# A selective-scan and mixture-of-experts kernel: three accumulating DMAs, casts on ScalarE, carried states in column 0, two scans in one

**Trace summary.** How to read it: one execution, slowest core, us unless ns; L and a number is a source line. 1 busy time by engine, 2 the same in 40 slices (tenths; PEclk the granted TensorE clock), 3 DMA queues, 4 the chain that set the end, 5 groups by cost and what they waited for, 6 DMA issues and landing times.

```text
span 1161.0 us, 14206 instructions
## 1 busy us (share of the span) xinstructions
PE 1057.2 (91%) x4386; PEld 621.4 (54%) x4386; DVE 825.9 (71%) x1139; ACT 687.1 (59%) x1321; POOL 674.9 (58%) x328
## 2 busy tenths in 40 slices
PE   9988699989989989999998996877999999999995
PEld 3333244435435435334443542423698898999895
DVE  5499899999999999999999999999441111111111
ACT  2677568758857856865874783554454444444440
POOL 6666665656676677677667667767334334333333
PEclk9999999899989989999988987888999999999998
DMA  2232523523452362254254335366179888888872
GB/s 57 71 103 81 148 90 108 130 93 110 127 145 80 111 161 92 97 143 136 77 157 125 99 102 144 111 183 173 38 194 203 198 209 187 196 195 208 190 178 21
DMA packets 102044, 153.07 MB, mean 132 GB/s; under 512 B 11106, under 2 KB 82226, under 8 KB 101968
## 3 DMA queue, kind: packets, MB, share of 16 engines
q1 hardware_dynamic: 84976, 127.58, 37.5%
q0 software_dynamic: 16992, 24.58, 11.3%
HBM read 126.03 MB, written 18.21 MB: 124 GB/s over the span
## 4 chain that ended last, share of the span: by engine, by line
PE 32%; issue 31%; POOL 20%; DVE 11%; ACT 4%; DMA 1%; POOLq 0%; DVEq 0%; SPq 0%; ACTq 0%
PE hp L1320 13%; POOL hc L632 12%; PE yp L1340 8%; DVE dbu L1593 5%; DVE hst L1576 5%; PE work L1340 5%; POOL lists L607 4%; PE y_ps L1193 2%; POOL h_all L600 2%; PE tr L1298 2%; ACT decay_ps L907 1%; PE work L1152 1%; DMA du<-sp_one 1%; PE work L1106 1%; PE work L1105 1%
## 5 line engine op out<-in xcount | busy, mean ns | idle before, releaser
L632 POOL TENSOR_TENSOR hc<-hst,c_bc 128x1536 f32<-128x1536 f32 x126 | 433.0, 3436 | 231.9 <-DVE dbu L1593 228.0
L1193 PE MATMUL y_ps<-hc,ident 128*128 128x512 f32 x756 | 392.9, 661 | 76.4 <-POOL hc L632 76.3
L907 ACT ACTIVATE decay_ps<-delta,a_neg 128x512 f32<-128x512 f32 x384 | 258.0, 687 | 183.3 <-DVE hst L1576 182.4
L1193 PEld LDWEIGHTS y_ps<-hc,ident 128*128 128x128 f32 x756 | 149.3, 207 | 280.9 <-issue 172.7
L1576 DVE TENSOR_TENSOR_SCAN hst<-decay_ps,h_last,dbu 128x512 f32<-128x512 f32 x192 | 232.7, 1267 | 4.3 <-ACT decay_ps L907 2.0
L1576 DVE TENSOR_TENSOR_SCAN hst<-decay_ps,dbu 128x512 f32<-128x512 f32 x192 | 220.9, 1205 | 5.8 <-ACT decay_ps L907 3.7
L662 POOL DMA_INDIRECT out<-ys,token x72 | 111.9, 1554 | 192.6 <-DMA out<-ys,token 69.4
L1593 DVE TENSOR_TENSOR dbu<-du,b_bc 128x1536 f32<-128x1536 f32 x128 | 222.8, 1741 | 0.3 <-DVE du L1434 0.2
L1025 ACT ACTIVATE xp<-tr,affine 64x256 f32<-64x256 f32 (+3 forms) x160 | 77.5, 536 | 138.0 <-PE tr L1298 137.5
L1320 PE MATMUL hp<-xp,w_sb 64*128 64x256 f32 (+1 forms) x1440 | 151.2, 361 | 0.0
L1320 PEld LDWEIGHTS hp<-xp,w_sb 64*128 64x128 f32 x1440 | 125.5, 187 | 19.3 <-issue 7.9
(11 more groups left out here) (228 smaller groups left out, 1004.3 us busy)
## 6 DMA issues: line engine op xcount, KB each, us to landing
b_bc<-b_scratch SPq DMA_DIRECT2D x64, 512.0 KB, 4.4
c_bc<-c_scratch SPq DMA_DIRECT2D x64, 512.0 KB, 5.3
w_sb<-w SPq DMA_DIRECT2D x40, 576.0 KB, 5.5
w_sb<-w SPq DMA_DIRECT2D x40, 288.0 KB, 4.0
w_sb<-w SPq DMA_DIRECT2D x40, 192.0 KB, 4.0
xt<-lists SPq DMA_DIRECT2D x32, 197.0 KB, 4.8
du<-sp_one POOLq DMA_DIRECT2D x7, 768.0 KB, 6.2
delta<-du POOLq DMA_DIRECT2D x7, 768.0 KB, 6.0
```

Source lines behind the costliest of these rows:

```text
L632: nc.gpsimd.tensor_tensor(hc[:, n % HS, :, :], hst[:, n % 2, :, :], c_bc[:, (n // CG) % 2, n % CG:n % CG + 1, :].broadcast_to([P, MT, CH]) ...
L907: nc.scalar.activation(decay_ps[:, m, :], delta[:, s, m, :], ACT.Exp, scale=a_neg[:, m, n:n + 1]).then_inc(decay_ready, 1)
L1193: mm = nc.tensor.matmul(y_ps[:, m, :], ident[:, :], hc[:, n % HS, m, :], start=False, stop=(n == N - 1))
```

**Starting point.**

| what | value |
|---|---|
| time, median of 3 runs | 1165.87 us (1165.54 to 1166.14) |
| the profiled execution's own time | 1162.8 us |
| its span | 1161.0 us |
| TensorE busy | 1057.2 us (91%) |
| VectorE busy | 825.9 us (71%) |
| ScalarE busy | 687.1 us (59%) |
| GpSimd busy | 674.9 us (58%) |
| mean granted TensorE clock | 0.951 |

**Task.**

```python
xn = layernorm(layernorm(h)); xin, res = split(xn @ in_proj_w.T)       # 384 channels each
xin = silu(causal_conv4(xin) + conv_b)
dt, Bm, Cm = split(xin @ x_proj_w.T, [48, 64])                         # 16 states
delta = softplus(dt @ dt_proj_w.T + dt_proj_b)
h_t = exp(delta_t * A) * h_(t-1) + delta_t * B_t * xin_t               # per channel and state
y_t = sum_n(h_t * C_t) + xin_t * D;  out = (y * silu(res)) @ out_proj_w.T
# then: top 2 of 8 experts, weights = softmax over the two, silu(x @ w1) @ w2
```

**Patch.** Softplus' sum is made by three accumulating DMAs into delta (of e, of the correction and of ln) in place of two and a sum on VectorE, and du is made at step 15 in place of 14. Casts and the weights of the router go to ScalarE. In odd chunks, from state 3 on, the carried state enters as column 0 of dbu (decay x h_last + du x B, made for all 16 states at once on GpSimd, copied by ScalarE) and the scan starts from zero; the decay's column 0 is then zero in tile 1, so that tiles 0 and 1 are one scan of 1024 columns, in even chunks for all states. The scatters go one to a step, pieces of the chunk ahead and behind move by a step, and two tiles of the first chunk's convolution are made on VectorE.

```diff
+CARRIED_FROM = 3
+
+
+SCATTERS = {n: n for n in range(2 * TPC)}
...
+def joined(c, n):
+
+    return c % 2 == 0 or n >= CARRIED_FROM
...
-            def add_terms(c):
+            def add_term(c, term):
 
                 s = c % 2
-                pool.wait_ge(minus_done, c)
+                ready, src = ((exp_done, du[:, s, :, :]), (minus_done, sp_one[:, :, :]), (ln_done, sp_ln[:, :, :]))[term]
+                pool.wait_ge(ready, c)
+                if c > 1 or term > 0:
+                    pool.wait_ge(terms_added, 16 * (3 * (c - 1) + term))
                 settle(pool, passed)
-                nc.gpsimd.dma_start(du[:, s, :, :], sp_one[:, :, :], accum_op=ALU.add).then_inc(corrected, 16)
-
-            def add_correction(c):
-
-                s = c % 2
-                pool.wait_ge(corrected, 16 * c)
+                nc.gpsimd.dma_start(delta[:, s, :, :], src, accum_op=ALU.add).then_inc(terms_added, 16)
+
+            def first_decays(c):
+
+                pool.wait_ge(a_ready, 1)
+                pool.wait_ge(terms_added, 48 * c)
                 settle(pool, passed)
-                nc.gpsimd.dma_start(delta[:, s, :, :], du[:, s, :, :], accum_op=ALU.add)\
-                    .then_inc(correction_added, 16)
+                nc.gpsimd.tensor_tensor(decay0[:, :, :], a_neg[:, :, :],
+                                        delta[:, c % 2, :, 0:1].broadcast_to([P, MT, N]), ALU.mult)\
+                    .then_inc(decay0_step, 1)
+
+            def first_column(c):
+
+                k = c // 2
+                pool.wait_ge(du_ready, c + 1)
+                pool.wait_ge(b0_loaded, 16 * (k + 1))
+                settle(pool, passed)
+                nc.gpsimd.tensor_tensor(dbu0[:, :, :], du[:, c % 2, :, 0:1].broadcast_to([P, MT, N]),
+                                        b0[:, :, :].broadcast_to([P, MT, N]), ALU.mult)
+                pool.wait_ge(decay0_exp, k + 1)
+                pool.wait_ge(last_saved, (k + 1) * N + 2)
+                nc.gpsimd.tensor_tensor(decay0[:, :, :], decay0[:, :, :], h_last[:, :, :], ALU.mult)\
+                    .then_inc(carry_step, 1)
+                pool.wait_ge(carry_step, k + 1)
+                if k > 0:
+                    pool.wait_ge(carried, k * (N - CARRIED_FROM))
+                nc.gpsimd.tensor_tensor(carry[:, :, :], decay0[:, :, :], dbu0[:, :, :], ALU.add)\
+                    .then_inc(carry_ready, 1)
...
                     if c > 1:
-                        for k in (LAST_SCATTERS if c == NCH - 1 else SCATTERS).get(n, ()):
-                            scatter(c - 2, k)
+                        if n in SCATTERS:
+                            scatter(c - 2, SCATTERS[n])
                     if c + 1 < NCH:
-                        if n == 11:
-                            add_terms(c + 1)
-                        if n == 12:
-                            add_correction(c + 1)
+                        if n in (9, 11, 12):
+                            add_term(c + 1, (9, 11, 12).index(n))
+                        if s == 0 and n == 13:
+                            first_decays(c + 1)
+                        if s == 0 and n == 15:
+                            first_column(c + 1)
...
             def router_exp(c):
+                s = c % 2
                 act.wait_ge(soft_step, 2 * c + 2)
                 nc.scalar.activation(col[:, 1, :], col[:, 0, :], ACT.Exp).then_inc(prob_exp, 1)
+                act.wait_ge(top_step, 2 * c + 2)
+                nc.scalar.activation(row[:, s, :, ROW_E:ROW_E + 2], top_i[:, :, 0:2], ACT.Copy).then_inc(experts_cast, 1)
+                nc.scalar.activation(row[:, s, :, ROW_ID:ROW_ID + 1].bitcast(I32),
+                                     token_no[:, bass.ds(c * TPC, TPC)].unsqueeze(2), ACT.Copy)
+                act.wait_ge(prob_exp, 3 * c + 1)
+                nc.scalar.activation(col[:, 2, :], col[:, 1, :], ACT.Ln, bias=1.0).then_inc(prob_exp, 1)
+                act.wait_ge(prob_exp, 3 * c + 2)
+                nc.scalar.activation(row[:, s, :, ROW_W], col[:, 2, :], ACT.Exp, scale=-1.0).then_inc(prob_exp, 1)
...
-                act.wait_ge(delta_ready, c + 1)
                 if c == 0:
+                    act.wait_ge(delta_ready, 1)
                     act.wait_ge(gates_taken, 2)
+                else:
+                    act.wait_ge(terms_added, 48 * c)
+                    settle(act, passed)
                 for n in range(N):
                     for m in range(MT):
                         i = (c * N + n) * MT + m
 
                         act.wait_ge(scanned, i + 1)
-                        nc.scalar.activation(decay_ps[:, m, :], delta[:, s, m, :], ACT.Exp,
+                        t = 1 if m == 1 and joined(c, n) else 0
+                        if m == 1 and (c, n) in [(0, 0)] + [(k, CARRIED_FROM) for k in range(1, NCH, 2)]:
+                            nc.scalar.activation(decay_ps[:, m, 0:1], a_neg[:, m, n:n + 1], ACT.Copy, scale=0.0)
+                        nc.scalar.activation(decay_ps[:, m, t:CH], delta[:, s, m, t:CH], ACT.Exp,
                                              scale=a_neg[:, m, n:n + 1]).then_inc(decay_ready, 1)
+                    if s == 1 and joined(c, n + 1) and n + 1 < N:
+                        if n + 1 == CARRIED_FROM:
+                            act.wait_ge(carry_ready, c // 2 + 1)
+                        nc.scalar.activation(dbu[:, (n + 1) % 2, :, 0:1], carry[:, :, n + 1:n + 2], ACT.Copy)\
+                            .then_inc(carried, 1)
...
                         if n == 6:
                             gres_out(c + 1, 0)
+                            rows_out(c + 1)
                         if n == 7:
-                            rows_out(c + 1)
+                            gres_out(c + 1, 1)
                         if n == 8:
-                            gres_out(c + 1, 1)
-                        if n == 9:
                             relu_out(c + 1, 0)
                             relu_out(c + 1, 1)
-                        if n == 10:
+                        if n == 9:
                             relu_out(c + 1, 2)
                             softplus_exp(c + 1)
+                    if begun and n == 10:
+                        post_norm_out(c - 1, 0)
+                        post_norm_out(c - 1, 1)
+                    if more:
+                        if n == 10:
                             softplus_one(c + 1)
                         if n == 11:
                             softplus_minus(c + 1)
-                    if begun and n == 11:
-                        post_norm_out(c - 1, 0)
-                        post_norm_out(c - 1, 1)
-                    if begun and n == 13:
-                        router_exp(c - 1)
...
+                    if s == 0 and n == 15:
+                        act.wait_ge(decay0_step, c // 2 + 1)
+                        nc.scalar.activation(decay0[:, :, :], decay0[:, :, :], ACT.Exp).then_inc(decay0_exp, 1)
...
-            for m in range(MT):
-                convolve(0, m)
+            convolve(0, MT - 1)
...
+            def first_convolution(m):
+
+                k, uses = pre_use(0, f"IN{m}")
+                dve.wait_ge(freed[k], uses + 2)
+                if m == 0:
+                    dve.wait_ge(halo_ready, 1)
+                acc = u_sb[:, 0, m, :]
+                for tap in range(TAPS):
+                    src, weight = xin[:, m, tap:tap + CH], conv_w[:, m, tap:tap + 1]
+                    if tap == 0:
+                        step = nc.vector.tensor_scalar(acc, src, weight, None, ALU.mult)
+                    else:
+                        dve.wait_ge(first_conv, TAPS * m + tap)
+                        step = nc.vector.scalar_tensor_tensor(acc, src, weight, acc, ALU.mult, ALU.add)
+                    step.then_inc(first_conv, 1)
...
             def softplus_end(c):
                 s = c % 2
-                dve.wait_ge(ln_done, c)
-                dve.wait_ge(correction_added, 16 * c)
-                nc.vector.tensor_tensor(delta[:, s, :, :], delta[:, s, :, :], sp_ln[:, :, :], ALU.add)\
-                    .then_inc(delta_ready, 1)
                 dve.wait_ge(silu_done, 2 * c + 1)
-                dve.wait_ge(delta_ready, c + 1)
+                dve.wait_ge(terms_added, 48 * c)
+                settle(dve, passed)
                 nc.vector.tensor_tensor(du[:, s, :, :], delta[:, s, :, :], u_sb[:, s, :, :], ALU.mult)\
                     .then_inc(du_ready, 1)
...
             def choose(c):
 
                 s = c % 2
-                t = top_step
-                dve.wait_ge(t, 5 * c + 2)
-                nc.vector.tensor_copy(row[:, s, :, ROW_E:ROW_E + 2], top_i[:, :, 0:2])
-                nc.vector.tensor_copy(row[:, s, :, ROW_ID:ROW_ID + 1].bitcast(I32),
-                                      token_no[:, bass.ds(c * TPC, TPC)].unsqueeze(2)).then_inc(t, 1)
-                dve.wait_ge(t, 5 * c + 3)
+                dve.wait_ge(experts_cast, c + 1)
...
```

(140 more changed lines are left out.)

**Forecast.** VectorE was taken to bound the scan stage. Gains of 43 us, less 12 us for ScalarE and some 3 us for TensorE, made net 28 us off 1165.9: 1138 us, 8 times in 10 between 1123 and 1153.

**Effect.** The edit hardly moved the run time (-0.34%).

| | before | after |
|---|---|---|
| time, median of 20 runs each | 1164.78 us | 1160.61 us |
| ratio, 95% interval | | 0.9966 (0.9954 to 0.9977) |
| profiled execution, its own time and span | 1162.8, 1161.0 us | 1159.84, 1158.1 us |
| VectorE busy | 825.9 us | 831.3 us |
| GpSimd busy | 674.9 us | 745.0 us |

A forecast was written before the change was run, and what follows sets the result against it.

The forecast's parts named there:

- the list of what comes back: Losses set against the 43 us of gains: 12 us for waits on ScalarE in seven chunks, some 3 us for TensorE.
- the reading that VectorE bounds the stage: Scan stage: VectorE is busy 92.06 of 95 us, in order; one step costs it three scans and one dbu product.
- The sum into delta leaves VectorE, and the wait for its DMA with it: Scan stage, seven chunks: the sum's 12.3 us and 6.2 us of idling for the DMA go, no new wait: 18.5 us.
- Scans without h_last: Thirteen steps of four odd chunks lose the operand, 0.18 us in each of 52 steps: 9.4 us gained.
- Joining two scans saves a start-up in 115 steps: Scan stage: one start-up, estimated at 0.05 us, saved in each of 115 steps, about 6 us gained.
- ScalarE late behind the silus, and a second such place: Joined scans await two decays: wait after silus grows about 1 us, row-squares, gate and rows_out step joins it; 12 us lost.
- Casts and the router's weights leave VectorE: Two casts, the sum with one and the reciprocal leave VectorE: about 4 us gained.
- Two tiles of the first convolution on VectorE: Ahead of the scans, eight of TensorE's 24 convolution matmuls stay, the others run on VectorE: about 5 us of start-up gained.
- TensorE delays the gate: Scan stage: TensorE, little less busy than VectorE at 87.52 us, gives back some 3 us by delaying the gate.

**Why the prediction was wrong.**

The prediction was 1138 us, 28 us less than before, with a range of 1123 to 1153; measured were 1160.61 us against 1164.78, 4 us less. The direction held and the size did not.

**The main cause: a scatter of rows, issued by GpSimd behind each of eight states, starts inside VectorE's product dbu and is held by it; this makes the hc product on GpSimd late, and the late hc holds the next dbu.** The change had spread the eight scatters of a chunk, before in clusters of one to three, one behind each of states 0 to 7. The step that failed is the list of what comes back: it had terms for ScalarE's lateness and for TensorE, and none for GpSimd. Behind it stands the reading that VectorE bounds the stage, a step costing it three scans and one product, as if these had lengths of their own. In the trace after, scatters took 2193 ns on average (1155 before) and the dbu products 1965 to 1995 ns (1740 before); a held step lasts 5.98 us and an undisturbed one 5.15.

This part of the change costs as much by itself: with the scatters alone spread, the kernel of before took 1186.15 us against 1163.12, 23 us more. With hc cut from 3.44 to 3.02 us in the changed kernel, so that a scatter starts before the product, no product behind a scatter was held in chunks 2 to 7, and the kernel took 1135.67 us against 1163.76 of before. The holds behind scatters make 25 us: chunks 2 to 6 and the last lasted 96.0, 96.3, 95.7, 96.7, 95.7 and 92.6 us, and with the short hc 92.1, 92.0, 91.5, 92.4, 91.4 and 88.4. Chunk 0, which has no scatters, gave 0.8 more.

Putting the scatters back in their clusters took the changed kernel to 1151.4 us, and putting them where VectorE has other work to 1148.72, not all of the way. In the clusters a late hc held another two-input product, of 128x64 elements, for 2.6 to 2.8 us in place of 0.23 at the end of each of chunks 2 to 6. With the sum into delta and its wait gone, those places had less room than before.

For hc against dbu this agrees with the Trainium skill, SBUF — State Buffer, § SBUF: two separate sides: VectorE and GpSimd take one pair of ports in turn, and a VectorE instruction with two SBUF inputs fully blocks against a GpSimd operation that reads SBUF. The trace of the kernel of before with the scatters alone spread has it in one pair of numbers: a scatter that started 0.26 us into the gate, which has one input in PSUM, took 1.08 us, and one that started 0.22 us into dbu took 2.44. By the same section of the Trainium skill whichever starts first keeps the pair for the whole instruction. For the scatter's issue the measurement differs, and it decides: with the short hc an issue that started 0.14 us ahead of dbu took 1.00 us, and dbu started beside it and took 1.73.

The other terms, each as the prediction put it and as it was measured:

- *The sum into delta leaves VectorE, and the wait for its DMA with it: 18.5 us.* Right, as long as the scatters keep away. The last two steps of a chunk went from 16.33 to 14.00 us (chunk 4), and by 2.0 to 3.2 us in each of seven chunks, 17.7 us together, although three DMAs now run one after the other. With the scatters back in their clusters these two steps of chunk 4 last 16.57 us, and the gain is gone.
- *Scans without h_last: 9.4 us.* The mechanism was right, the size a little too large: in chunk 1, which has no scatters, undisturbed steps fell from 5.32 to 5.15 us, but steps that something else bounds, as those of states 5 and 6, did not. Over four odd chunks it makes some 7 us.
- *Joining two scans saves a start-up in 115 steps: 6 us.* Wrong. An undisturbed step lasts 5.15 us joined and not joined. A pair and a single last 3.32 us until the product starts, three scans 3.37, but then the joined scan starts 1.82 us after the product started and the plain one 1.76. With the joined scan split and nothing else changed, the kernel whose scatters lie beside VectorE's other work took 1142.62 us in place of 1148.72.
- *ScalarE late behind the silus, and a second such place: 12 us.* The mechanism was right, the size too large. Where nothing is held, the step of state 5 went from 6.04 to 6.71 us, some 0.7 us in seven chunks, 5 us; the second place, state 7, lasts 5.15 to 5.17 in the trace after.
- *Casts and the router's weights leave VectorE: 4 us.* Right: state 13 of chunk 4 went from 6.43 to 5.64 us, 0.8 us in each of seven chunks (odd ones gain more, by the scans without h_last), 5.5 us.
- *Two tiles of the first convolution on VectorE: 5 us.* The first product starts 7.8 us earlier, but the scan of state 2 then waits 5.83 us for hc, which stands behind GpSimd's embedding gathers; 2 us are left.
- *TensorE delays the gate: 3 us.* It did not: the gate's step in even chunks is 6.79 us long in both kernels.
- Not in the forecast: the last step of the last chunk went from 10.67 to 7.65 us, 3 us. With the scatters alone spread in the kernel of before it fell as much, so this is what spreading them gave.

The measured gains are 17.7 + 7 + 5.5 + 2 + 3 = 35 us, where the forecast had 43, and ScalarE costs 5 where the forecast had 15 for it and TensorE. That is 30 us net, close to the forecast's 28 by errors on either side, and close to the 28 us by which the changed kernel with the short hc beat the kernel before. Less 26 us for the held products, 4 are left, near the 4 measured. What stays open is why a 1024-column scan starts later behind the product; and a schedule of scatters without any hold and with the full hc was not found.

**What to carry to other kernels.**

Where GpSimd and VectorE alternate on SBUF, look at which instruction of one starts inside which of the other: a scatter's issue on GpSimd took 1.00 us when it started 0.14 us ahead of a two-input product, and 2.61 when it started 0.04 us behind it, and each step so held was 0.83 us longer. Evenly spread is not the same as hidden; such issues go beside instructions that read PSUM or into steps where VectorE has other work, and the room there has to be counted again when work is taken from it. An engine that is idle for a third of the time still sets the length of its partner's instructions.

**What the runs showed of the hardware.**

- An indirect DMA's issue on GpSimd takes 1.00 us when it starts 0.14 us ahead of VectorE's product with two SBUF inputs, and neither is slowed (product 1.73 us). When it starts 0.04 to 0.28 us behind the start of a free product it takes 2.35 to 2.61 us and ends some 0.9 us after the product. In a product that hc holds, it starts 0.16 us behind the end of hc, takes 2.33 us and ends 0.87 us after the product.
- The issue of an accumulating DMA, which has no indices to read, is not held: in the changed kernel it started 0.05 us into dbu and took 0.89 to 0.98 us, and dbu took 1.73. That the indices make the difference is an inference; no run here tried it.
- The effect has two states: hc shorter by 0.42 us removed the whole of 0.85 us from each held product, as the chain of holds never starts.
- The profile counts the time that a product stands still as busy. A product of 128x8 elements shows 0.14 us free and 0.98 us when it meets the running hc, one of 128x64 elements 0.23 and 2.81 us.
- In the start of one execution, that of the short hc with the scatters beside VectorE's other work, TensorE's granted clock was 0.50, its lower level of 1.2 GHz, from 20 to 35 us, where the others had 1.00; in the 5 us before, TensorE was busy for 3.34 us, little less than in the others (3.47 and more). The first product came at 55.6 us, and at 47.8 with the same hc and one scatter a step. Chunk 1 began only 2.9 us later, since the 5.8 us wait for the gathers fell away.
